# Columns in chunks of 64 with all dimensions of 4 rows, and layer 3's sums over dimensions in four 64x64 tiles

**Profiler page.** The page is one execution under the profiler, slowest core; times in us unless marked ns, Lnnn a source line. Parts: engine busy times, 40 slices in busy tenths (PEclk is TensorE's granted clock), DMA queues, the critical chain, the costliest instruction groups (busy, mean ns, idle before and its releaser), DMA issues.

```text
span 753.3 us, 11038 instructions
## 1 busy us (share of the span) xinstructions
PE 693.0 (92%) x4273; PEld 294.6 (39%) x4273; DVE 494.7 (66%) x468; ACT 380.1 (50%) x726; POOL 363.3 (48%) x388
## 2 busy tenths in 40 slices
PE   1368798989999999999999999999999999999987
PEld 0112233444434444444444444444444344343442
DVE  4017386876888568487888568477888557477930
ACT  1041455465555565446565655547564655545432
POOL 6777777767777472725665472715665000000000
PEclk9987899999999999999999999999999999999999
DMA  6038264656666536355665536256655545245500
GB/s 127 7 56 181 29 129 92 124 108 120 119 120 119 117 53 120 67 115 117 119 117 118 117 68 121 53 114 117 118 118 118 112 78 115 41 104 114 111 2 0
DMA packets 56578, 73.30 MB, mean 97 GB/s; under 512 B 16742, under 2 KB 23534, under 8 KB 56510
## 3 DMA queue, kind: packets, MB, share of 16 engines
q1 hardware_dynamic: 44237, 69.42, 46.1%
q0 software_dynamic: 12288, 3.17, 4.0%
HBM read 5.43 MB, written 0.01 MB: 7 GB/s over the span
## 4 chain that ended last, share of the span: by engine, by line
PE 86%; DVE 4%; ACT 3%; POOL 3%; issue 2%; SPq 1%; DMA 1%; ACTq 0%; DVEq 0%
PE acc L545 43%; PE acc L535 11%; PE misc L568 6%; PE ring L521 5%; PE ring L595 4%; PE ring L528 3%; DVE prod L437 3%; PE misc L577 3%; POOL emb L204 3%; PE misc L560 2%; PE ring L586 2%; PE misc L512 2%; PE ring L587 2%; PE misc L552 1%; SPq L186 1%
## 5 line engine op out<-in xcount | busy, mean ns | idle before, releaser
L437 DVE TENSOR_TENSOR prod<-ring,x1w 128x1024 f32<-128x1024 f32 x384 | 443.3, 1217 | 168.4 <-PE ring L521 158.3
L204 POOL DMA_INDIRECT emb<-in_table,idx x384 | 363.1, 946 | 214.7 <-issue 113.7
L545 PE MATMUL acc<-prod,w 128*64 128x512 f32 x1536 | 374.7, 606 | 6.8 <-DVE prod L437 4.6
L241 ACT ACTIVATE squares<-ring 120x1024 f32<-120x1024 f32 x96 | 98.2, 1025 | 131.8 <-PE ring L528 131.8
L545 PEld LDWEIGHTS acc<-prod,w 128*64 128x64 f32 x1536 | 95.7, 136 | 174.7 <-issue 129.8
L535 PE MATMUL acc<-squares,w 120*64 120x512 f32 x384 | 102.0, 620 | 1.2 <-ACT squares L241 1.2
L273 ACT ACTIVATE diag<-misc,own_row 128x192 f32<-128x192 f32 x256 | 83.2, 455 | 8.9 <-PE misc L552 8.9
L285 ACT ACTIVATE gram<-misc 128x416 f32<-128x416 f32 x64 | 57.8, 905 | 55.9 <-PE misc L568 54.3
L568 PEld LDWEIGHTS misc<-diag,x2t 128*64 128x64 f32 x1024 | 53.1, 135 | 36.6 <-issue 35.6
L568 PE MATMUL misc<-diag,x2t 128*64 128x104 f32 x1024 | 57.5, 253 | 0.7 <-ACT x2t L265 0.7
L232 ACT ACTIVATE x0p<-misc 48x256 fp32r<-48x256 f32 x128 | 48.4, 378 | 16.9 <-PE misc L512 15.6
(11 more groups left out here) (55 smaller groups left out, 280.5 us busy)
## 6 DMA issues: line engine op xcount, KB each, us to landing
x1w<-x SPq DMA_DIRECT2D x256, 256.0 KB, 5.3
emb<-in_table,idx POOLq DMA_INDIRECT x384, 2.4
wt<-in_wt SPq DMA_DIRECT2D x1, 512.0 KB, 5.3
w<-in_w SPq DMA_DIRECT2D x1, 384.0 KB, 4.5
w<-in_w SPq DMA_DIRECT2D x2, 192.0 KB, 5.1
wt1a<-in_wt SPq DMA_DIRECT2D x1, 256.0 KB, 5.1
idx<-in_ids SPq DMA_DIRECT2D x1, 180.0 KB, 3.3
wt1b<-in_wt SPq DMA_DIRECT2D x1, 128.0 KB, 4.2
```

The source lines that it names most:

```text
L204: nc.gpsimd.indirect_dma_start(out=emb[:, t % 2, f, :], out_offset=None, in_=x["tables"][f], in_offset=bass.IndirectOffsetOnAxis(ap=idx[:, ...
L241: nc.scalar.activation(squares[:, c, :], ring[b][0:ONE].rearrange("p k c -> p (k c)"), ACT.Square)\
L437: nc.vector.tensor_tensor(prod[:, (STEPS * q + s) % NZ, :], ring[n % 2].rearrange("p k c -> p (k c)"), x1w[:, q % 2, h, :], ALU.mult).then ...
L545: m = nc.tensor.matmul(acc[q % 2][H * k:H * k + H, :], w1[:, h * FGS + f, :], z[:, k * BLK:(k + 1) * BLK], start=s == 0, stop=s == STEPS - 1)
```

**Old kernel.**

- median of 3 runs: 755.39 us (755.38 to 755.79)
- the profiled execution's own time: 755.11 us
- its span in the profile: 753.3 us
- TensorE matmul busy (PE): 693.0 us, 92%
- VectorE busy (DVE): 494.7 us, 66%
- ScalarE busy (ACT): 380.1 us, 50%
- GpSimd busy (POOL): 363.3 us, 48%
- chain that ended last, on PE: 86%
- granted TensorE clock, mean: 0.982

**Task.**

```python
B, F, D = 2048, 24, 16
X0 = stack([tbl_f[ids[:, f]] for f in range(24)])           # (B, 24, 16)
Xk = X0
for W in (W0, W1, W2):                                      # 64 outputs each
    Wr = W.reshape(24, H_prev, 64)
    Xk = einsum('bfd,bhd,fho->bod', X0, Xk, Wr)
    outs.append(Xk.sum(axis=2))                             # sum over d
h = concat([outs..., dense_ctx])                            # (B, 208)
h = relu(h @ W_top1 + b_top1); h = relu(h @ W_top2 + b_top2)
y = h @ W_top3
```

**Modification.** A chunk that holds all dimensions is now 64 columns with 4 rows (`CB = 4`). The diagonals are four masked copies in place of eight. `gram_of` is called once a slot and issues 32 matmuls of 64 partitions by 52 columns, in four 64x64 tiles of the array; it was called twice, with 8 matmuls of 128 partitions by 104 columns each. Its place in the slot changes, and the copies and semaphore counts follow.

```diff
-CB = 128 // D
+CB = 64 // D
 G = BLK // 128
+GC = BLK // 64
@@ copy_turned (ScalarE)
-                    rows = pair[...].rearrange("p k (j r g b) -> p r g (k j) b", r=4, g=G, b=CB)
+                    rows = pair[...].rearrange("p k (j r g b) -> p r g (k j) b", r=4, g=GC, b=CB)
...
@@ copy_gram(q, part) (ScalarE)
-                act.wait_ge(gram_ready, 2 * q + part + 1)
+                act.wait_ge(gram_ready, q + 1)
...
-                    gram[:, :, first:first + cols].rearrange("p f (c b) -> p c b f", b=CB),
-                    misc[part][:, 0:cols * GF].rearrange("p (c b f) -> p c b f", b=CB, f=GF), copy,
+                    gram[:, :, first:first + SB].rearrange("p f (c r b) -> p r c b f", r=2, b=CB)[:, part],
+                    misc[part][:, 0:CH * CB * GF].rearrange("p (c b f) -> p c b f", b=CB, f=GF), copy,
@@ slot (ScalarE)
                 elif q >= 1:
                     copy_gram(q - 1, 0)
+                    copy_gram(q - 1, 1)
...
-                else:
-                    if q >= 1:
-                        copy_gram(q - 1, 1)
-                    if sums == "plain":
-                        square(p, 2, n % 2)
-                        copy_x1(p)
+                elif sums == "plain":
+                    square(p, 2, n % 2)
+                    copy_x1(p)
@@ TensorE
-            def gram_of(q, part):
+            def gram_of(q):
                 width = CB * GF
-                for g in range(G):
-                    for odd in range(2):
-                        m = nc.tensor.matmul(misc[part][H * odd:H * odd + H, g * width:(g + 1) * width], x2t[:, g, part, :],
-                                             diag[:, q % 2, part * G + g, :, FC * odd:FC * odd + GF], start=True, stop=True)
+                for c in range(CH):
+                    for part in range(2):
+                        rows = slice(64 * part, 64 * part + 64)
+                        for odd in range(2):
+                            m = nc.tensor.matmul(misc[part][H * odd:H * odd + H, c * width:(c + 1) * width], x2t[rows, c % G, c // G, :],
+                                                 diag[rows, q % 2, c, :, FC * odd:FC * odd + GF], start=True, stop=True)
@@ slot (TensorE); t is the tile turned in this slot, or None
                     turn(t)
-                contract(q, 6)
-                if t is None and q >= 1:
+                elif q >= 1:
                     pe.wait_ge(x2t_copied, q)
                     pe.wait_ge(diag_done, q + 1)
-                    gram_of(q - 1, 0)
+                    gram_of(q - 1)
+                contract(q, 6)
...
                 contract(q, 8)
-                if t is None and q >= 1:
-                    gram_of(q - 1, 1)
                 contract(q, 9)
...
                     add_pairs(p, 2 if plain else 1, n % 2)
+                if t is not None:
+                    pe.wait_ge(turn_copied, t + 1)
+                    gram_of(q - 1)
                 contract(q, 10)
...
-                    pe.wait_ge(turn_copied, t + 1)
-                    gram_of(q - 1, 0)
                     if plain:
                         layer1(p, 2)
                     if late:
+                        layer1(p, 0)
                         pe.wait_ge(squared, 3 * p + 2)
                         add_pairs(p, 2, n % 2)
-                        layer1(p, 0)
-                    gram_of(q - 1, 1)
-                    if late:
                         layer1(p, 1)
```

More of the change, by code:

```diff
@@ L228, in copy_turned @@
                 for odd in range(2):
-                    rows = pair[64 * odd:64 * odd + TURNED].rearrange("p k (j r g b) -> p r g (k j) b", r=4, g=G, b=CB)
+                    rows = pair[64 * odd:64 * odd + TURNED].rearrange("p k (j r g b) -> p r g (k j) b", r=4, g=GC, b=CB)
                     for r in range(4):
                         cols = x0p[64 * (r % 2):64 * (r % 2) + TURNED, t % 2, r // 2, :]
-                        last = nc.scalar.activation(cols.rearrange("p (g j e b) -> p e g j b", g=G, e=2, b=CB)[:, odd],
+                        last = nc.scalar.activation(cols.rearrange("p (g j e b) -> p e g j b", g=GC, e=2, b=CB)[:, odd],
                                                     rows[:, r], copy)
@@ L263, in copy_x2t @@
                 if q >= 1:
-                    act.wait_ge(gram_ready, 2 * q)
+                    act.wait_ge(gram_ready, q)
                 nc.scalar.activation(x2t[:, :, :, :].rearrange("p g k o -> p (g k o)"), misc[1][:, :], copy).then_inc(x2t_copied, 1)
@@ L270, in diagonals @@
                 if q >= 2:
-                    act.wait_ge(gram_ready, 2 * q - 2)
+                    act.wait_ge(gram_ready, q - 1)
                 for b in range(CB):
@@ L278, in copy_gram @@
             def copy_gram(q, part):
-                act.wait_ge(gram_ready, 2 * q + part + 1)
+                act.wait_ge(gram_ready, q + 1)
                 if q % GP == 0 and q > 0 and part == 0:
                     act.wait_ge(out2_ready, q // GP)
-                cols = G * CB
-                first = q % GP * SB + part * cols
+                first = q % GP * SB
                 nc.scalar.activation(
-                    gram[:, :, first:first + cols].rearrange("p f (c b) -> p c b f", b=CB),
-                    misc[part][:, 0:cols * GF].rearrange("p (c b f) -> p c b f", b=CB, f=GF), copy,
+                    gram[:, :, first:first + SB].rearrange("p f (c r b) -> p r c b f", r=2, b=CB)[:, part],
+                    misc[part][:, 0:CH * CB * GF].rearrange("p (c b f) -> p c b f", b=CB, f=GF), copy,
                 ).then_inc(gram_copied, 1)
@@ L781, in _ @@
             pe.wait_ge(diag_done, SLOTS)
-            gram_of(LAST, 0)
-            gram_of(LAST, 1)
+            gram_of(LAST)
             pe.wait_ge(gram_copied, 2 * SLOTS)
```

**Effect.** Faster: a run takes 1.1% less time than it did.

The changed kernel took 746.94 us (median of 4 runs, 744.99 to 748.63); before, 755.38 us (754.39 to 755.79, 4 runs). The ratio is 0.9889, with a 95% interval of 0.9863 to 0.9916: 8.4 us less.

The account below looks back on a forecast made before the run. TensorE was taken to bound the steady slots: 0.35 us saved a slot, about 9.5 us over 27 slots, plus 1 to 2 us from ScalarE's relief, gave 744.5 us from 755.38 us, range 732 to 762 us.

Parts of the forecast that it names:

- TensorE sets the end: Steady slots: the chain of waits runs almost wholly through TensorE; only roughly the first five of 32 slots wait on others.
- Four tiles follow every 0.06 us, 0.96 us for 16 groups: Layer-3 sums: 64 smaller instructions run as 16 groups of four, 0.96 us a slot in place of 1.46 us.
- The 0.045 us of half the columns at the old rate: Layer-3 sums, best case: groups of four follow every 0.045 us, 0.73 us in all.
- A third tiling costs one more change of 0.15 us: Layer-3 sums: their own tiling adds one switch a slot, 0.15 us, as when leaving the spreading's 64-row tiles.
- 0.35 us a slot saved: TensorE's slot: 1.46 us of old sums less 0.96 us of new and 0.15 us for the switch.
- 9.5 us over 27 slots bound by TensorE: Steady part: the 0.35 us saved a slot adds up to about 9.5 us over 27 slots.
- ScalarE's relief brings 1 to 2 us: Start and layer-3 hand-overs: four fewer diagonal copies, 1.8 us a slot off ScalarE, gain 1 to 2 us in all.
- The delay of the copies is hidden: After the layer-3 sums: the first copy is delayed by less than the slack before the next slot's transposes.
- The strongest way to end slower, 30 ns for each small instruction, 775 us: Layer-3 sums: no four-deep overlap, 64 instructions take 1.92 us, 0.6 us a slot more with the switch; slower overall: 0.20.

**Why the prediction was right.**

The forecast was 744.5 us in a range of 732 to 762; 746.94 us was measured. The main cause: layer 3's sums over dimensions now run in four 64x64 tiles of the array side by side, which shortens their time on TensorE from 1.46 to about 1.08 us a slot. TensorE is the limit in nearly every slot, so 0.345 us a slot is passed on to the end. With the same small matmuls issued one half of the rows after the other, so that for nearly all of the time only two tiles run at once, the sums took 1.82 us a slot and the kernel 771.34 us, 24 us more.

- *TensorE sets the end.* It held: the chain of waits runs through TensorE from slot to slot, and the gain repeats in each (a slot of 18.77 us now takes 18.44 us, one of 17.79 us takes 17.42 us).
- *Four tiles follow every 0.06 us, 0.96 us for 16 groups.* It held: from group to group 0.058 us pass, 0.93 us for 16. The 0.045 us of half the columns at the old rate was not reached, and with only two tiles at once the step was 0.058 us too. What sets it, the weight loads or the matmuls or something else, was not tried.
- *A third tiling costs one more change of 0.15 us.* It held. With the old 128x64 tiles, but all the sums of a slot in one block in the new place, the block took 1.62 us, 0.15 us above the sum of the two old blocks, while the contraction behind it fell from 1.01 to 0.86 us. With the new tiles both prices are paid: one inside the block (16 groups of 0.058 us are 0.93 us, and it takes 1.08 us in nearly every slot), one in the 1.01 us of the contraction behind. With the block moved on by one contraction, so that it stood between two, a slot lost another 0.15 us, and the kernel took 752.42 us. The Trainium skill, "TensorEngine Tiling (Array Packing)", Key Properties, says that changing the tiling mode, not just the tile, drains TensorE. The trace agrees as to the cost, 0.15 us at each of these changes.
- *0.35 us a slot saved.* Measured 0.345. With one block in the new place and the old tiles 0.03 us a slot were lost, so the tiles themselves bring 0.38.
- *9.5 us over 27 slots bound by TensorE.* The last slot began 9.2 us earlier, but this closeness is in part luck. Only the start was to be left out, roughly five slots, as bound by gathers and set-up; yet slots 1 to 3 gained as much as later ones (slot 1 fell from 17.56 to 17.18 us). What they brought was lost again in two other places. Slot 4, the first with the sum over `W2`, lost 0.35 us: TensorE waits 0.87 us there for the copy of the second half, which comes later in the slot in the new order. And slot 0 lost 0.69 us in the profiled run, where the clock stayed low for longer.
- *ScalarE's relief brings 1 to 2 us.* This was the term that failed. ScalarE's busy time fell from 380.1 to 336.3 us, and nothing came of it: with each of the four diagonal copies done twice, which gives ScalarE its old load back, the slots stayed at 18.44 and 17.43 us, and the kernel took 745.17 us. TensorE hardly waited for anything before (from 180 to 700 us it was busy 517.8 of 520 us), so there was nothing to gain.
- *The delay of the copies is hidden.* True between most slots, but not in slot 4, and not behind the last slot, where no contraction hides it. There TensorE waits 1.69 us for both copies before the sum over `W2`; before it waited 0.97 us, since the first copy ran beside the second block.
- *The strongest way to end slower, 30 ns for each small instruction, 775 us.* It did not happen: 64 instructions in 0.93 us are 15 ns each. It was no idle worry, though: with only two tiles at a time they follow every 27 ns on average, and the kernel is slower than before by 15.8 us.

**What to carry to other kernels.**

Splitting matmuls into more, smaller ones pays when the pieces fall into different tiles of the array and are issued in turn; here the order of two loops decided between 8 us won and 16 us lost. Count time by groups that run side by side, not by instructions. A block in its own tiling belongs where the tiling changes anyway (here 0.15 us a slot, 5 us in all). Work taken from an engine on which nobody waits is worth nothing by itself (here eight copies a slot instead of four cost no time). Joining two blocks saves nothing by itself, and it can lay a copy bare that ran beside the second block (here 0.72 us more waiting behind the last slot).

**What the runs showed of the hardware.**

**The step of small matmuls goes by the group.** Groups of four 64x64 tiles with 52 columns followed every 0.058 us, groups of two of them also every 0.058 us, and groups of two 128x64 tiles with 104 columns every 0.092 us (medians of the single starts in the traces). Halving the columns did not halve the step.

**The granted clock fell in the tail of some runs.** Two stretches of the kernel after (columns: busy us of PE, PEld, DVE, ACT and POOL with counts, granted clock, DMA share, GB/s), and then, in timelines, the sum over `W2` behind the last slot in the kernel before, in the kernel after, and in the run with each diagonal copy done twice:

```profile
300.00:420.00 120.00, 119.27 (x1005) 50.65 (x1004) 89.49 (x80) 61.68 (x111) 65.85 (x71) 1.00 0.55 109
717.00:725.00 8.00, 5.23 (x93) 4.86 (x85) 0.00 (x0) 2.69 (x6) 0.00 (x0) 0.79 0.00 0
```

```profile
728.75 2.84 PE L577 MATMUL misc<-gram,w 128*64 128x128 f32 x48 [0.97 <-ACT gram L285]
```

```profile
719.33 4.51 PE L578 MATMUL misc<-gram,w 128*64 128x128 f32 x48 [1.69 <-ACT gram L286]
```

```profile
718.88 2.84 PE L585 MATMUL misc<-gram,w 128*64 128x128 f32 x48 [1.69 <-ACT gram L293]
```

The granted clock, a mean of the levels 2.4 and 1.2 GHz, is 0.79 in that stretch after the change, and the same 48 instructions take 1.67 us more. TensorE had just been idle for 0.79, 0.69 and 1.69 us between short blocks. The run with each diagonal copy done twice had the same 1.69 us of idleness and kept its clock; so did the run with the old tiles in one block, with 1.66 us. The runs with two tiles at a time and with the block one contraction later show 4.50 us. So the idle gaps go with the fall but do not decide it. It stands in three of the four traces with 64x64 tiles and in neither of the two with 128x64 tiles; whether the change makes it more frequent stays open.

The 1.5 us given back behind the last mark are the sum of it: 1.67 us for the fall of the clock and 0.72 us for the longer wait are lost, and about 0.9 us are won by the shorter blocks, two of which stand there.

The start shows the same kind of difference. From 57 to 73 us the granted clock was 0.68 before the change, 0.57 after it, and 0.68 again in the run with each diagonal copy done twice (stretches of the three traces in this order):

```profile
57.00:73.00 16.00, 14.46 (x46) 4.16 (x48) 11.70 (x11) 3.46 (x9) 12.08 (x13) 0.68 0.86 185
```

```profile
57.00:73.00 16.00, 14.09 (x40) 3.78 (x40) 10.38 (x10) 2.22 (x5) 12.10 (x13) 0.57 0.86 175
```

```profile
57.00:73.00 16.00, 14.27 (x46) 4.10 (x48) 11.62 (x12) 3.34 (x9) 12.04 (x14) 0.68 0.88 184
```

Slot 0, which begins at 62 us, took 30.30, 30.99 and 30.42 us. So the profiled run of the changed kernel, at 747.39 us, met both: the longer stretch of low clock at the start and the fall in the tail. The clock goes with the spread of its runs as well: the mean granted clock was 0.984 in the fastest (744.99 us) and 0.976 in the slowest (748.63 us). An estimate for the kernel without the two is 747.39 - 1.67 - 0.57 = 745.15 us (4.51 less 2.84 us for the sum over `W2`, 30.99 less 30.42 us for slot 0); with each diagonal copy done twice it took 745.17 us.
